# First attention half next to the second half on TensorE, in a gated cross-attention and FFN block

## The chip, the core and the metric

The kernel runs on one core of a Trainium2 chip (trn2). The metric is device microseconds (us) of one execution. The engines are named as in the profile: PE is TensorE's matmul, PEld its weight load, DVE is VectorE, ACT is ScalarE, POOL is GpSimd, SP is SyncE, whose queue issues the loads and the transposing DMAs.

## What is computed

The block takes 64 sequences of 64 tokens with 256 features, in float32. Cut to what matters:

```python
x = x + tanh(g_xattn[0]) * xattn(layernorm(x), ctx_2048, Wq, Wk, Wv)
x = x + tanh(g_ffn[0]) * ffn(layernorm(x), w_gate, w_up, w_down)

# xattn: 32 heads of 8 features; q, k, v are projections
q = rmsnorm(q); k = rmsnorm(k)
attn = softmax(einsum("bhnd,bhmd->bhnm", q, k) * 8 ** -0.5)
out = einsum("bhnm,bhmd->bhnd", attn, v)

# ffn: 256 -> 1024 -> 256
gated = silu(x @ w_gate.T) * (x @ w_up.T)
out = gated @ w_down.T
```

## The kernel before

**Tiling.** Two sequences (128 tokens) make a pair; there are 32 pairs, and four pairs make a group for the FFN. A float32 product of the projections and the FFN is made of three matmuls in a rounded type (high times high, high times low, low times high: lines 402 to 404), accumulated in one PSUM bank. The scores are matmuls of 64 rows with fp16 operands (line 459), and probabilities times values are float32 matmuls of 128 rows by 32 columns (line 474), four column strips side by side. Each of the 16 such calls of one half shows as two matmuls in the trace, so one attention half is 32 matmuls and 32 weight loads.

**Two halves.** `scores(pair, r)` and `attend(pair, r)` work on half of the heads, r = 0 or 1. `exps` on ACT turns the scores of a half into the probabilities `p32[:, r]`. `attend(pair, 0)` waits for the values (`v_taken`), for the pair before to have been normalised out of the output bank `o_ps` (`attn_done`), and for the first half's probabilities. `attend(pair, 1)` waits for the second half's. `take_oT` on ACT reads `o_ps` once both halves are counted in `pv_done`; `out_transposes` on PE turns the result back, and DVE normalises it and adds the residual.

**Slots.** The order of each engine is written out by hand. A fill with an order of its own comes first, and then `emit(s)` writes one slot for each s from 8 (`WRITTEN`) to 39; "slot 12" below is the one with s = 12. In a slot different pairs are at different stages: `s.back(1)` is projected, `s.back(2)` gets its scores, `s.back(3)` its output transposes, `s.back(4)` its second transposes for the FFN. Spread between these are six FFN pieces: "G" and "U" are gate and up products of one of eight hidden chunks (six matmuls of 512 columns), "D" half of a down product of one pair (twelve matmuls of 256 columns). The four slots of a group have, in turn: six D; two D and G0, U0, G1, U1; G2 to U4; G5 to U7.

**What a G or U piece sets off.** ACT takes a tanh of the gate bank (line 692), DVE multiplies it with the gate (line 937) and with the up bank (line 942), ACT rounds the product (line 696), POOL makes the remainder `h_lo` (line 1172). The pieces share three PSUM banks, so a piece waits until the one three pieces ahead of it has been read: `U` for line 937 of the chunk before (`gt_done`), `G` for line 942 of the chunk two before (`h_done`).

**What else runs in a slot.** The Newton steps for the q and k norms are on POOL (lines 1150 to 1157), then DVE scales q and k (line 866) and splits q, ACT and POOL split k (lines 675 and 1163), and SP issues three transposing DMAs (lines 322 and 331), which the scores of the next slot wait for. POOL also makes the reciprocal deviations of the layer norms (line 1142), which DVE's normalisations wait for (lines 832 and 912).

Of the kernel before, what the change touches and what calls it, by code (L numbers as in the profile page):

```python
# [113 lines left out]
def run(work, pair, *more):  # L114

    if pair.exists():
        work(pair, *more)
# [7 lines left out]
WRITTEN = FILL_PAIRS + 1  # L125
# [35 lines left out]
def flamingo_block(nc, x, ctx_in, g_attn, g_ffn, w_qkv, w_up, w_down, out):  # L161
# [8 lines left out]
    with stack:  # L170
# [225 lines left out]
        def _(pe):  # L396
# [208 lines left out]

            def emit(s):
                run(project, s.back(1), "qk")
                run(attend, s.back(3), 1)
                run(y_transposes, s.back(4))
                run(project, s.back(1), "v")  # L610
                ffn_piece(s.back(2), 0)
                run(out_transposes, s.back(3))
                run(transposes, s)
                run(scores, s.back(2), 0)
                ffn_piece(s.back(2), 1)
                ffn_piece(s.back(2), 2)
                run(scores, s.back(2), 1)
                run(attend, s.back(2), 0)
                ffn_piece(s.back(2), 3)
                ffn_piece(s.back(2), 4)  # L620
                ffn_piece(s.back(2), 5)

            fill()
            slots(emit)


# [649 lines left out]
```

## Time and profile before

| | us |
|---|---|
| median of 3 runs | 501.89 |
| the three runs | 501.14, 501.89, 502.23 |
| the profiled execution | 502.29 |
| its span, first to last instruction | 500.4 |

The profiled execution is one execution on its own, 0.40 us above the median; 1.89 us of its time lie outside the span. The profile gives for each engine the busy time, and for each idle stretch what ended it. Matmuls are pipelined, and their ends are modelled: from one matmul to the next, the start times are what counts.

### The profile page before, as it was taken

To read this page: it belongs to the slowest core of one execution; us is meant where nothing else is said; L and a number is where in the kernel's file an instruction comes from. 1 tells how busy PE (TensorE), PEld (TensorE's weight loads), DVE (VectorE), ACT (ScalarE), POOL (GpSimd) and SP (SyncE) were. 2 spreads that over 40 slices of the span, in tenths; PEclk is the share of its full clock that TensorE was granted. 3 is DMA by queue.
4 is the path that set the end of the run, shared out by engine and by line. 5 is a ranking of instruction groups with operands and counts; after the bars stand their busy time and mean duration, and the time that the engine had idled before them with its cause. 6 is when DMAs were issued, how large, how long until landed. Compare 5 with 4: busy or idle time off the path is not lost.

```text
span 500.4 us, 13852 instructions
## 1 busy us (share of the span) xinstructions
PE 463.1 (93%) x5504; PEld 396.0 (79%) x5504; DVE 345.7 (69%) x784; ACT 265.9 (53%) x586; POOL 308.0 (62%) x647
## 2 busy tenths in 40 slices
PE   2576778998999999999999999999999999999997
PEld 1465665777988898889988898889988898769887
DVE  5757867778578857787678867787678867754441
ACT  3546756656366635664466635765466635651340
POOL 1687775777567755777567755777567755732340
PEclk9869889999999999999999999999999999999999
DMA  6287866244474446335464446335463345320101
GB/s 189 85 149 129 147 116 150 54 85 88 85 127 86 71 64 114 74 64 86 85 127 85 79 56 114 78 62 86 85 128 65 64 57 89 59 32 1 43 0 43
DMA packets 117136, 42.58 MB, mean 85 GB/s; under 512 B 102992, under 2 KB 116304, under 8 KB 117072
## 3 DMA queue, kind: packets, MB, share of 16 engines
q1 hardware_dynamic: 112800, 37.50, 42.6%
q10 hardware_dynamic: 4272, 4.20, 2.6%
q8 instruction: 44, 0.72, 0.6%
q14 instruction: 20, 0.16, 0.1%
HBM read 12.32 MB, written 4.19 MB: 33 GB/s over the span
## 4 chain that ended last, share of the span: by engine, by line
PE 73%; POOL 7%; DVE 6%; DMA 5%; issue 3%; SPq 2%; ACT 2%; POOLq 0%; DVEq 0%; ACTq 0%
PE bank L402 21%; PE bank L404 19%; PE bank L403 19%; PE bank L474 5%; PE bank L459 4%; PE bank L484 2%; DMA kT<-kz 2%; PE bank L492 2%; POOL nt L1150 2%; DMA xbuf<-x 1%; POOL rqk L1157 1%; SPq L331 1%; POOL nt L1152 1%; POOL nt L1154 1%; PE bank L416 1%
## 5 line engine op out<-in xcount | busy, mean ns | idle before, releaser
L1172 POOL TENSOR_TENSOR h_lo<-hb,h_hi 128x512 fp32r<-128x512 f32 x64 | 83.3, 1302 | 54.1 <-ACT h_hi L696 53.5
L402 PE MATMUL bank<-yT_hi,wup_hi 128*128 128x512 f32 x256 | 105.2, 411 | 0.5 <-DVE hb L937 0.4
L403 PE MATMUL bank<-yT_lo,wup_hi 128*128 128x512 f32 x256 | 101.2, 395 | 0.0
L404 PE MATMUL bank<-yT_hi,wup_lo 128*128 128x512 f32 x256 | 101.1, 395 | 0.0
L402 PE MATMUL bank<-wdn_hi,h_hi 128*128 128x256 f32 x256 | 74.2, 290 | 0.1
L636 ACT ACTIVATE p<-bank 128x512 f32<-128x512 f32 x128 | 69.2, 596 | 7.9 <-PE bank L459 7.8
L404 PE MATMUL bank<-wdn_hi,h_lo 128*128 128x256 f32 x256 | 72.0, 281 | 0.0
L403 PE MATMUL bank<-wdn_lo,h_hi 128*128 128x256 f32 x256 | 71.9, 281 | 0.0
L1163 POOL TENSOR_TENSOR kz<-qk,kz 128x256 f16<-128x256 f32 x58 | 43.9, 776 | 44.0 <-ACT kz L675 44.0
L402 PE MATMUL bank<-wqkv_hi,tT_hi 128*128 128x256 f32 x192 | 60.0, 313 | 10.6 <-DVE tT_lo L838 5.9
L696 ACT ACTIVATE h_hi<-hb 128x512 fp32r<-128x512 f32 x64 | 40.3, 629 | 54.2 <-DVE hb L942 54.2
L937 DVE SCALAR_TENSOR_TENSOR hb<-hb,bank 128x512 f32<-128x512 f32 x64 | 43.2, 675 | 26.5 <-ACT hb L692 26.4
L692 ACT ACTIVATE hb<-bank 128x512 f32<-128x512 f32 x64 | 38.0, 594 | 41.9 <-PE bank L404 41.8
L402 PEld LDWEIGHTS bank<-yT_hi,wup_hi 128*128 128x128 f32 x256 | 48.0, 188 | 12.9 <-DVE hb L937 0.8
L404 PEld LDWEIGHTS bank<-yT_hi,wup_lo 128*128 128x128 f32 x256 | 48.1, 188 | 11.7
L403 PE MATMUL bank<-wqkv_lo,tT_hi 128*128 128x256 f32 x192 | 56.5, 294 | 0.0
L404 PE MATMUL bank<-wqkv_hi,tT_lo 128*128 128x256 f32 x192 | 56.4, 294 | 0.0
L403 PEld LDWEIGHTS bank<-yT_lo,wup_hi 128*128 128x128 f32 x256 | 48.1, 188 | 8.9
L402 PEld LDWEIGHTS bank<-wdn_hi,h_hi 128*128 128x128 f32 x256 | 48.3, 189 | 1.9 <-DVE hb L937 0.4
L402 PEld LDWEIGHTS bank<-wqkv_hi,tT_hi 128*128 128x128 f32 x192 | 39.0, 203 | 13.5 <-ACT tT_hi L642 6.4
L942 DVE TENSOR_TENSOR hb<-hb,bank 128x512 f32<-128x512 f32 x64 | 43.9, 685 | 7.2 <-PE bank L404 2.2
L403 PEld LDWEIGHTS bank<-wdn_lo,h_hi 128*128 128x128 f32 x256 | 48.4, 189 | 0.0
(73 smaller groups left out, 950.1 us busy)
## 6 DMA issues: line engine op xcount, KB each, us to landing
xbuf<-x SPq DMA_DIRECT2D x32, 128.0 KB, 3.3
cbuf<-ctx_in SPq DMA_DIRECT2D x32, 128.0 KB, 2.5
out<-obuf ACTq DMA_DIRECT2D x7, 512.0 KB, 3.8
stage<-w_up SPq DMA_DIRECT2D x4, 512.0 KB, 5.1
stage<-w_down SPq DMA_DIRECT2D x2, 512.0 KB, 4.5
kT<-kz SPq DMA_TRANSPOSE x58, 4.5
stage<-w_qkv SPq DMA_DIRECT2D x2, 384.0 KB, 4.3
out<-obuf ACTq DMA_DIRECT2D x4, 128.0 KB, 1.7
```

The lines of the kernel that those rows point to most:

```text
L402: mm(o, lh, rh, start=first, stop=False)
L403: mm(o, lh, rl, start=False, stop=False)
L404: return mm(o, ll, rh, start=False, stop=last)
L459: last = mm(o[:, tt, b, :], kT[rows, b, g, :], qT[rows, g, b, :], start=True, stop=True)
L474: last = mm(o_ps[32 * j:32 * j + 32, col:col + SEQ], vz[:, s.ring(2), t, b, :, :].rearrange("p a c -> p (a c)"), p32[:, r, u, tt * P + b * ...
L636: nc.scalar.activation(p32[:, r, u, :], s_ps[u][:, :], ACT.Exp, scale=SCALE).then_inc(S["p_done"], 1)
L692: nc.scalar.activation(hb[:, c % 3, :], ffn_bank(piece)[:, :], ACT.Tanh, scale=0.5).then_inc(S["tanh_done"], 1)
L696: nc.scalar.activation(h_hi[:, c, :], hb[:, c % 3, :], ACT.Copy).then_inc(S["h_hi_done"], 1)
L937: v.scalar_tensor_tensor(out=buf, in0=buf, scalar=1.0, in1=ffn_bank(piece)[:, :], op0=ALU.add, op1=ALU.mult).then_inc(S["gt_done"], 1)
L942: v.tensor_tensor(buf, buf, ffn_bank(piece)[:, :], ALU.mult).then_inc(S["h_done"], 1)
L1163: last = g.tensor_tensor(kz_rows(s, 1, a), k32(a), kz_rows(s, 0, a), ALU.subtract)
L1172: g.tensor_tensor(h_lo[:, c, :], hb[:, c % 3, :], h_hi[:, c, :].bitcast(F32), ALU.subtract).then_inc(S["h_lo_done"], 1)
```

## The change

In each slot from slot 9 on (`s.pair() > WRITTEN`), PE issues `attend(s.back(3), 0)` directly ahead of `attend(s.back(3), 1)`. It no longer issues `attend(s.back(2), 0)` behind the second scores of the slot before. So the first half of pairs 6 to 31 moves past three FFN pieces and the next slot's q and k projections. Nothing else changes; every matmul, wait and increment of the half is the same.

```diff
             def emit(s):
                 run(project, s.back(1), "qk")
+                if s.pair() > WRITTEN:
+                    run(attend, s.back(3), 0)
                 run(attend, s.back(3), 1)
                 run(y_transposes, s.back(4))
                 run(project, s.back(1), "v")
...
                 run(scores, s.back(2), 1)
-                run(attend, s.back(2), 0)
                 ffn_piece(s.back(2), 3)
                 ffn_piece(s.back(2), 4)
                 ffn_piece(s.back(2), 5)
```

## Rows read from the trace of the kernel before

**Rows 1.** The page: its head, the busy time of PE, the chain by engine.
```profile
span 500.4 us, 13852 instructions
PE 463.1 (93%) x5504; PEld 396.0 (79%) x5504; DVE 345.7 (69%) x784; ACT 265.9 (53%) x586; POOL 308.0 (62%) x647
...
PE 73%; POOL 7%; DVE 6%; DMA 5%; issue 3%; SPq 2%; ACT 2%; POOLq 0%; DVEq 0%; ACTq 0%
```

**Rows 2.** Windows: stretch, its length, busy time of each engine, clock, DMA share, GB/s.
```profile
121.00:430.00 309.00, 309.00 (x3802) 267.01 (x3802) 225.94 (x521) 174.67 (x394) 203.74 (x436) 1.00 0.48 84
...
172.80:186.92 14.12, 14.12 (x200) 13.40 (x204) 8.76 (x25) 6.06 (x15) 8.31 (x20) 1.00 0.47 66
```

**Rows 3.** Timeline of PE, slots 12 and 13: start, length, line, matmul, count.
```profile
148.68 0.41 PE L459 MATMUL bank<-qT,kT 64*128 64x64 f16 x16
149.02 0.50 PE L402 MATMUL bank<-yT_hi,wup_hi 128*128 128x512 f32 x1
149.35 0.40 PE L403 MATMUL bank<-yT_lo,wup_hi 128*128 128x512 f32 x1
...
151.69 0.40 PE L404 MATMUL bank<-yT_hi,wup_lo 128*128 128x512 f32 x1
152.02 0.41 PE L459 MATMUL bank<-qT,kT 64*128 64x64 f16 x16
152.36 0.65 PE L474 MATMUL bank<-p,vz 128*32 128x64 f32 x32
152.95 0.50 PE L402 MATMUL bank<-yT_hi,wup_hi 128*128 128x512 f32 x1
153.28 0.40 PE L403 MATMUL bank<-yT_lo,wup_hi 128*128 128x512 f32 x1
...
158.74 0.65 PE L474 MATMUL bank<-p,vz 128*32 128x64 f32 x32
159.32 0.44 PE L492 MATMUL bank<-ident,yn 128*128 128x128 f32 x2
```

**Rows 4.** Timeline of PE inside one half: those running at 152.59, and at 152.94.
```profile
152.36 0.43 PE L474 MATMUL bank<-p,vz 128*32 128x64 f32 x16
...
152.73 0.29 PE L474 MATMUL bank<-p,vz 128*32 128x64 f32 x7
```

**Rows 5.** Timeline of PE in the fill: a second half that follows a first directly.
```profile
44.51 0.65 PE L474 MATMUL bank<-p,vz 128*32 128x64 f32 x32 [0.60 <-ACT p L636]
```

**Rows 6.** Timeline of PE and SP: the last waits of PE with attention work.
```profile
114.88 3.22 SPq L331 DMA_TRANSPOSE kT<-kz  x2
...
116.43 0.44 PE L492 MATMUL bank<-ident,yn 128*128 128x128 f32 x2 [1.05 <-DVE yn L912]
...
120.59 0.41 PE L459 MATMUL bank<-qT,kT 64*128 64x64 f16 x16 [0.73 <-issue]
...
441.59 0.41 PE L459 MATMUL bank<-qT,kT 64*128 64x64 f16 x16 [0.83 <-DMA kT<-kz]
```

**Rows 7.** Line 331 between 112 and 121 us: its transposes from issue to landing.
```profile
DMA to landing us min/median/max: 3.8/4.1/4.3
```

**Rows 8.** Timelines of DVE and PE, slots 13 and 14.
```profile
166.01 0.41 PE L459 MATMUL bank<-qT,kT 64*128 64x64 f16 x16
...
166.03 0.69 DVE L866 TENSOR_TENSOR qk<-bank,rqk 128x512 f32<-128x512 f32 x1 [0.20 <-POOL rqk L1157]
...
168.38 0.65 DVE L937 SCALAR_TENSOR_TENSOR hb<-hb,bank 128x512 f32<-128x512 f32 x1
...
169.84 0.39 PE L402 MATMUL bank<-yT_hi,wup_hi 128*128 128x512 f32 x1
...
171.96 0.69 DVE L942 TENSOR_TENSOR hb<-hb,bank 128x512 f32<-128x512 f32 x1
...
175.49 0.41 DVE L832 TENSOR_SCALAR xn<-xbuf,mv,rstd 128x256 f32<-128x256 f32 x1 [0.51 <-POOL rstd L1142]
...
176.16 0.38 PE L413 MATMUL bank<-ident,xn 128*128 128x128 f32 x2
```

## The prediction, made before the change was built

> **What bounds the kernel.** I read the page first. PE is busy 93% of the span and holds 73% of the chain that ended last; no other engine is busy over 69% [rows 1]. A busy PE is not yet a bound, so I went to the windows: from 121 to 430 us, 309 of 500 us, PE is busy 309.00 us, at granted clock 1.00, with 267 us of weight loads beside it [rows 2]. In that stretch nothing makes PE wait; the other engines wait for it. What the change does to the time there is what it does to the distance from one matmul's start to the next.
>
> So the third view was PE's timeline of one slot, read by start times. It shows that time is lost where the shape of the matmul changes, not inside a run of equal ones. One attention half starts at 152.36, and the FFN's next matmul at 152.95: 0.59 us for the half. The second half of the slot after takes 0.58 (158.74 to 159.32) [rows 3]. Inside the half, the length of a matmul is 0.22, so the last of the 32 starts at 152.36 + 0.65 - 0.22 = 152.79. The 31 distances between take 0.43 us, 13.9 ns each, and the rest, 152.95 - 152.79 = 0.16 us, is the exit: the time from the last start of the half to the first start of another shape [rows 3, 4]. The change puts the two halves end to end, so one such exit of each pair may go. Last, I looked for stretches where PE does wait, since a gain in front of such a wait is lost.
>
> **The change, part by part.**
>
> *Taken out behind the second scores.* Before, three changes of shape follow each other: scores 152.02, half 152.36, FFN 152.95, and the FFN's second matmul at 153.28. The scores take 0.34 to the half's start. In the same slot the first scores go straight to an FFN piece: 148.68 to 149.02, also 0.34, and the FFN's second matmul comes 0.33 later in both places [rows 3]. So without the half between, scores and FFN keep their distances, and what goes is 152.36 to 152.95: **0.585 us**, the mean of 0.59 and 0.58.
>
> *Put in ahead of the second half.* No new change of shape: q and k projections go over to an attention half there as before, and y's transposes come behind it as before. What is added is 32 matmuls of the shape that follows them. If the seam is like the inside, that is 32 x 13.9 ns = **0.445 us**. The trace doesn't show this seam. Where halves lie together in the fill, a wait for `exps` stands between them [rows 5], so they don't price the seam. The bounds: the seam costs a step like any inside (0.014 us), or a whole exit again (0.16), and then the half costs 0.585 and nothing is gained. The two halves differ in the address of their operands only, and these change inside a half as well, between its groups of four column strips, without a gap. I take the low value.
>
> The page TensorEngine Tiling (Array Packing) of the Trainium skill says under Key Properties that a change of tiling mode, not of the tile alone, drains the engine. The exit of 0.16 us [rows 3, 4] agrees with it; by this rule the seam, which keeps the mode, would cost nothing, and the sum would be as below.
>
> *Per slot:* 0.585 - 0.445 = **0.14 us**.
>
> *Waits of the moved half.* It goes later by three FFN pieces and a projection, so what it waits for (values, first half's probabilities, the normalisation of the pair before) is further back than now, where PE doesn't wait for it either. Its increment of `pv_done` is used by `take_oT` and the values' copy on ACT, and both want the second half too, which stays behind it. It issues no DMA and passes no other queue; on PE it is moved past three FFN pieces and twelve projection matmuls.
>
> *What comes earlier and later.* From q and k's projections to the second scores, PE's work of a slot comes 0.445 us later after the slot's start; the three FFN pieces behind the scores come 0.585 sooner after them. The half was cover for the chains of these pieces. (a) The last piece of slot 13, a "U" at 169.84, waits for line 937 of the gate ahead of the scores, which ends at 168.38 + 0.65 = 169.03: 0.81 spare. That chain starts with line 866 at 166.03, released by POOL, as near as nothing to the second scores (166.01) [rows 8]. Were it fixed to the scores, 0.81 - 0.585 = 0.23 us would be left. (b) DVE's list then runs on, to line 942 of the last chunk at 171.96, and its lag behind PE grows by up to 0.585. ACT, POOL's `h_lo` and the reciprocal deviation follow, and on this waits line 832, whose end, 175.49 + 0.41 = 175.90, the transposes at 176.16 need [rows 8]. Spare now 0.26; these come 0.445 later themselves, so 0.26 + 0.445 - 0.585 = 0.12 us is left. Both are above nothing, by little. I cost them at nothing, with the bound that they fail by a few tenths in two of four slots. (c) The transposes of q and k are made from the slot's start, and the scores that need them come in the next slot after one half more: 0.445 - 0.14 = 0.30 more room.
>
> *How many slots count.* 26 pairs move, 6 to 31. At the start the bound is not PE. In slot 10 it waits 1.05 us for `yn`, and 0.73 us ahead of the first scores, where the profile names nothing. The two k transposes there take 3.22 us of SP from 114.88 on, so the second is issued at about 116.5, and with a landing of 3.8 to 4.3 us it is there at 120.3 to 120.8, against a start at 120.59 [rows 6, 7]. This chain runs over DVE, POOL and SP and doesn't hold the moved half, so pairs 6 and 7 gain nothing: 24 are left, and 24 x 0.14 = **3.4 us**. At the end, in slot 33, PE waits 0.83 us for a k transpose [rows 6]. Of that chain's way I know that slot 32, where it begins, starts earlier by the 22 pairs 8 to 29 (3.1) and by the half that is then still to come (0.445): 3.5. Inside slot 32 the chain can lose up to 0.445 again, where DVE takes an FFN product ahead of line 866 that now comes 0.445 later, so between 3.1 and 3.5, and I take 3.3. Pair 31 adds 0.14. The sum is again 3.4.
>
> **The sum.** The profiled execution, 502.29 us, less 3.4 is 498.9; the median of the runs is 0.40 below that execution, so 501.89 - 3.4 = **498.5 us**, 0.7% faster. A difference of 0.2% (1.0 us) is about what a measurement of this kernel can tell from none.
>
> **The rivals.**
>
> *The seam costs an exit.* If the exit belongs to the end of a half (its last write, its increment) and not to the change of shape, the two halves cost 0.585 each and the time stays: **501.9 us**. For it: no row shows a free seam. Against it: inside a half, the step from one group of four strips to the next, and from one pass over the columns to the next, costs nothing that the rows show [rows 4]. To it I add cases in which stalls eat the whole gain: 0.13 for within 1 us.
>
> *The cover is missed.* The spare of (a) or (b) is under what DVE and POOL vary by, and PE stalls some 0.2 us at two places of each four slots: 0.4 x 6 rounds = 2.4 us back, **500.9 us**; with half of that 499.7. For it: 0.12 and 0.23 are small beside a line whose length changes with its neighbours. Against it: a stall doesn't build up, since it holds up PE and gives DVE room. 0.15, counted as faster.
>
> *The run of small instructions is too long.* This is the way to slower. Two halves are 128 instructions in 0.9 us; the longest run of now is scores and a half, 96 in 0.8. Up to its end nothing slows: the last seven of it start within 0.06 us [rows 4]. Over a slot with many down products 404 instructions take 14.12 us, 35 ns each [rows 2], so that a supply of one instruction in 35 ns is sure; one in 7 ns, the pace inside a half, is shown for 96 in a row and not for more. If the other 32 came at rate r, they would cost 32 x (r - 7 ns): it decides against the change from r = 11.4 ns, gives +0.9 - 0.14 us a slot at 35 ns, **520 us**, and at 15 ns 24 x 0.12 more, **505 us**. Against it: exits after 96 instructions (0.59) and after 64 (0.58) are alike, so the supply was not near its end. 0.10.
>
> The page TensorE: Matmul & The Clock Gate of the Trainium skill gives, in the table of figures at its head, a queue of 64 entries for TensorE. By that, a run of 128 would outlast the queue; so would the 96 of now, which the trace shows at full pace.
>
> **How the numbers follow.** The forecast, 2.7 to 4.1 us gained (0.14 ± 0.03 a pair), has 0.58; a larger gain, below 497.6, 0.04. The missed cover has 0.15, no difference 0.13, slower 0.10. Faster by over 0.2% is 0.58 + 0.04 + 0.15 = 0.77. The range goes from 497.6, where the larger gain begins, to 501.5: it takes in the forecast, the missed cover and the nearer half of no difference, and leaves out 0.10 + 0.04 + 0.06. The forecast's own range is 497.8 to 499.2.
>
> **What would show it.** PE's timeline: 64 matmuls of line 474 in one run, some 1.03 us to y's transposes (1.17 if the seam costs an exit, more if the supply runs dry), and the second scores 0.34 ahead of an FFN piece. The windows: a slot of 13.85 instead of 13.99 us with PE still busy throughout. The waits between 121 and 430 us: none of PE; the missed cover would show as PE waiting for line 937 ahead of a "U" or for line 832 ahead of the transposes. The first scores of slot 10 should start at 120.6 as now. The prediction is wrong if the seam shows 0.16 us, or if those waits come to over 0.4 us per four slots.

## The result, and the profile after

The changed kernel has a median of 497.73 us (7 runs, 496.89 to 499.86); the kernel before 501.30 (7 runs, 500.91 to 502.23). The ratio is 0.993, with a 95% interval of 0.9917 to 0.9942: 0.7% faster, 3.57 us by the medians. The profiled execution took 498.78 us, against 502.29.

The page, with its head, the busy times and the chain by engine:

```profile
span 497.0 us, 13852 instructions
...
PE 459.7 (92%) x5504; PEld 394.9 (79%) x5504; DVE 344.4 (69%) x784; ACT 266.2 (54%) x586; POOL 307.8 (62%) x647
...
PE 75%; POOL 6%; DVE 5%; DMA 4%; issue 4%; SPq 2%; ACT 2%; POOLq 0%; DVEq 0%; ACTq 0%
```

The span is 3.4 us shorter, and so is PE's busy time, with the same 5504 matmuls [rows 1]. Waiting was not removed: the same instructions take less of PE's time. The windows of slots 12 to 14, from one pair's halves to the next's (columns as in [rows 2]):

```profile
144.09:157.94 13.85, 13.85 (x162) 11.38 (x161) 11.01 (x23) 8.72 (x20) 10.83 (x21) 1.00 0.40 77
157.94:171.79 13.85, 13.85 (x161) 11.39 (x160) 11.35 (x26) 9.15 (x20) 10.46 (x21) 1.00 0.49 75
171.79:185.80 14.01, 14.01 (x200) 13.37 (x199) 9.16 (x26) 6.19 (x15) 8.46 (x21) 1.00 0.40 74
```

PE is busy from end to end in each, as before, at the same clock (1.00). The one with many down products takes 14.01 for 14.12 [rows 2]. PE's timeline shows where it goes:

```profile
120.57 0.41 PE L459 MATMUL bank<-qT,kT 64*128 64x64 f16 x16 [1.00 <-issue]
...
144.09 1.10 PE L474 MATMUL bank<-p,vz 128*32 128x64 f32 x64
145.12 0.44 PE L492 MATMUL bank<-ident,yn 128*128 128x128 f32 x2
145.31 0.36 PE L402 MATMUL bank<-wqkv_hi,tT_hi 128*128 128x256 f32 x1
145.52 0.28 PE L403 MATMUL bank<-wqkv_lo,tT_hi 128*128 128x256 f32 x1
...
151.81 0.41 PE L459 MATMUL bank<-qT,kT 64*128 64x64 f16 x16
152.14 0.50 PE L402 MATMUL bank<-yT_hi,wup_hi 128*128 128x512 f32 x1
152.48 0.40 PE L403 MATMUL bank<-yT_lo,wup_hi 128*128 128x512 f32 x1
...
165.67 0.41 PE L459 MATMUL bank<-qT,kT 64*128 64x64 f16 x16
...
168.68 0.39 PE L404 MATMUL bank<-yT_hi,wup_lo 128*128 128x512 f32 x1
168.91 0.40 PE L402 MATMUL bank<-yT_hi,wup_hi 128*128 128x512 f32 x1
...
175.68 0.38 PE L413 MATMUL bank<-ident,xn 128*128 128x128 f32 x2
...
438.28 0.41 PE L459 MATMUL bank<-qT,kT 64*128 64x64 f16 x16 [0.64 <-DMA kT<-kz]
```

The two halves are one run of 64 matmuls, 144.09 to 145.12: 1.03 us. At 13.9 ns a step that is 63 steps (0.876) and one exit (0.16), so the seam between the halves, with a wait and an increment in it, costs one step like any other. Nor is it the change of PSUM bank that costs the exit: where one FFN piece follows another (168.68 to 168.91), PE goes over to another bank, with a wait and an increment, in the 0.23 us that is usual between two FFN matmuls. The second scores go straight to the FFN (151.81 to 152.14, 0.33), which keeps its 0.33 to 0.34 to the next matmul. From the second scores of slot 12 to those of slot 13 it is 13.86 us, against 13.99 [rows 3, 8]. At the ends, the first scores of slot 10 start where they did, and those of slot 33 at 438.28 instead of 441.59 [rows 6]: the distance between them fell from 321.00 to 317.71 us.

PE's own waits list nothing from 121 to 427 us. A short wait can hide there, since a matmul's modelled end covers it; it shows in the waits of the weight load. That view of the changed kernel from 125 to 427 us (total, times, longest) has one group:

```profile
PEld bank L459 <- issue: 9.7, 38, 0.4
```

These 38 are weight loads of the scores; the kernel before has the same group, 9.4 us in 37, and no other. No weight load waits for DVE in this view. DVE's timeline gives the two spares of the prediction (lines behind the edit have moved by one, so 937 is 938 here and 832 is 833):

```profile
167.88 0.66 DVE L938 SCALAR_TENSOR_TENSOR hb<-hb,bank 128x512 f32<-128x512 f32 x1
...
175.00 0.42 DVE L833 TENSOR_SCALAR xn<-xbuf,mv,rstd 128x256 f32<-128x256 f32 x1 [0.52 <-POOL rstd L1143]
```

(a) The gate ends at 167.88 + 0.66 = 168.54, and the "U" that needs it starts at 168.91: 0.37 us to spare. (b) Line 833 ends at 175.42 and the transposes start at 175.68: 0.26.

### The profile page after: what moved, and what is told of

Its sections match the earlier page's. It is cut to its first block, busy times and chain, and to the rows that moved or that the text cites. A ratio compares the mean times of both kernels' runs of the same rounds, so it can differ in the third digit from the quotient of the medians.

```text
span 497.0 us, 13852 instructions
## 1 busy us (share of the span) xinstructions
PE 459.7 (92%) x5504; PEld 394.9 (79%) x5504; DVE 344.4 (69%) x784; ACT 266.2 (54%) x586; POOL 307.8 (62%) x647
## 4 chain that ended last, share of the span: by engine, by line
PE 75%; POOL 6%; DVE 5%; DMA 4%; issue 4%; SPq 2%; ACT 2%; POOLq 0%; DVEq 0%; ACTq 0%
PE bank L402 22%; PE bank L404 19%; PE bank L403 19%; PE bank L474 5%; PE bank L459 4%; PE bank L484 2%; PE bank L492 2%; DMA kT<-kz 2%; SPq L331 1%; POOL nt L1153 1%; POOL nt L1155 1%; POOL nt L1151 1%; PE bank L413 1%; PE bank L416 1%; DMA stage<-w_qkv 1%
## 5 line engine op out<-in xcount | busy, mean ns | idle before, releaser
L404 PEld LDWEIGHTS bank<-wdn_hi,h_lo 128*128 128x128 f32 x256 | 48.4, 189 | 0.0
```

The lines of the kernel that those rows point to most:

```text
L404: return mm(o, ll, rh, start=False, stop=last)
```

## The experiments

Two questions were open. Is the gain the exit between two shapes of matmul, or something else that went with the move? And if it is the shape, can more be had of it? The diffs are against the changed kernel, where nothing else is said.

### The changed kernel again

No edit.

> The changed kernel itself, run again beside the others. All theories: 497.7 us, ratio to the kernel before 0.993. Its runs spread from 496.9 to 499.9, wider than those of before; if that spread belongs to the kernel, it is seen here again.

Measured: 497.81 us (497.16 to 500.12), ratio 0.9948 (0.9928 to 0.9968). Its profiled execution took 497.16 us, 1.62 less than the one above. Nearly all of that is there early: the first scores of slot 10 start at 118.98 instead of 120.57. From there to the first scores of slot 33 it takes 317.78 us, against 317.71. So between these two executions the middle of the kernel repeats to 0.1 us, and the fill differs by 1.6; distances inside the middle measure better than medians. The spread of the runs is seen again (3.0 us); the kernel before, beside it, has 2.4 in 11 runs.

What doesn't repeat are the two spares. Timelines of DVE and PE:

```profile
166.32 0.66 DVE L938 SCALAR_TENSOR_TENSOR hb<-hb,bank 128x512 f32<-128x512 f32 x1
167.24 0.39 PE L402 MATMUL bank<-yT_hi,wup_hi 128*128 128x512 f32 x1
...
173.43 0.41 DVE L833 TENSOR_SCALAR xn<-xbuf,mv,rstd 128x256 f32<-128x256 f32 x1 [0.52 <-POOL rstd L1143]
174.01 0.40 PE L413 MATMUL bank<-ident,xn 128*128 128x128 f32 x2
```

(a) is 167.24 - 166.98 = 0.26 us here, for 0.37 above, and (b) 174.01 - 173.84 = 0.17, for 0.26. Within each execution they repeat from group to group to 0.02 us.

### The halves apart again, in the same slot

```diff
-                run(project, s.back(1), "qk")
                 if s.pair() > WRITTEN:
                     run(attend, s.back(3), 0)
+                run(project, s.back(1), "qk")
                 run(attend, s.back(3), 1)
```

> The first half goes to the same slot as in the change, but ahead of the projections of q and k, so that twelve matmuls stand between the halves. It has left the FFN pieces, and every wait is as far back as in the change; only the seam is gone. Theory (the gain is the exit that goes away at the seam, 0.14 us a pair): the gain is gone, 501.3 us or within 1 us of it, two runs of 32 matmuls with 0.58 us each. Rival (the gain comes from moving the half away from the scores and the FFN, by what other engines wait for): 497.7 us as with the change.

Measured: 505.75 us (503.84 to 506.78), ratio 1.0092 (1.0074 to 1.0110), slower than both numbers expected, and than the kernel before by 4.75 us. PE is busy for 309.00 of the 309.00 us from 121 to 430, and no weight load waits for another engine. PE's timeline:

```profile
141.05 0.39 PE L403 MATMUL bank<-yT_lo,wup_hi 128*128 128x512 f32 x1
141.28 0.40 PE L404 MATMUL bank<-yT_hi,wup_lo 128*128 128x512 f32 x1
141.60 0.65 PE L474 MATMUL bank<-p,vz 128*32 128x64 f32 x32
142.19 0.39 PE L402 MATMUL bank<-wqkv_hi,tT_hi 128*128 128x256 f32 x1
142.41 0.28 PE L403 MATMUL bank<-wqkv_lo,tT_hi 128*128 128x256 f32 x1
142.53 0.28 PE L404 MATMUL bank<-wqkv_hi,tT_lo 128*128 128x256 f32 x1
```

A half on its own between wide products pays three times. The distance to it is 0.32 where two FFN matmuls are 0.23 apart: 0.09. It ends with an exit, 0.16 less the step of 0.014 that it replaces: 0.14 to 0.15. And the first product behind it is 0.22 from its second instead of 0.12: 0.10. Together some 0.33 us. From the times: (505.75 - 497.81)/24 = 0.33. The theory counted the exit alone, so it missed too; its rival fell, since nothing waits and the gain is gone. In the kernel before, the half stood behind the scores, which pay the way in and the slow first product in any case; so there it cost only 0.14.

A change of shape, in what follows, is a step in PE's order between tiles of 128*128 (products and transposes), 128*32 (halves) and 64*128 (scores). The kernel before has seven in a slot: into and out of the second half, into and out of the first scores, into the second scores, on to the first half, and out of it. The changed kernel has six, and this one eight.

### y's transposes between the halves

```diff
                     run(attend, s.back(3), 0)
-                run(attend, s.back(3), 1)
                 run(y_transposes, s.back(4))
+                run(attend, s.back(3), 1)
```

> The changed kernel with the two y transposes between the halves; the halves are still in one slot, 0.2 us apart. Theory, with the count of the changes of shape put right (after 6 a slot, before 7, the run with q and k's projections between the halves 8, which cost 7.9 us more than the change, 0.33 a slot): 8 here too, and the same price if the price hangs on the shape alone, 497.8 + 7.9 = 505.7 us. Rival (the price hangs on going over to the rounded type of the products; the transposes are of the halves' own plain type): only the exit of 0.14 us is paid, 24 x 0.14 = 3.4, 501.2 us. Rival 2 (the halves need only be near each other, not adjacent): 497.8 us.

Measured: 505.60 us (505.11 to 505.81), ratio 1.0085 (1.0072 to 1.0099). The count above was made before this run, and the 505.7 worked out for 8 changes held. PE's timeline:

```profile
144.40 0.65 PE L474 MATMUL bank<-p,vz 128*32 128x64 f32 x32
144.99 0.44 PE L492 MATMUL bank<-ident,yn 128*128 128x128 f32 x2
145.35 0.65 PE L474 MATMUL bank<-p,vz 128*32 128x64 f32 x32
145.94 0.38 PE L402 MATMUL bank<-wqkv_hi,tT_hi 128*128 128x256 f32 x1
146.16 0.28 PE L403 MATMUL bank<-wqkv_lo,tT_hi 128*128 128x256 f32 x1
```

What stands between the halves here is two transposes in plain float32, not products in the rounded type, and the price is the same as with q's and k's projections between. So it isn't enough for the halves to be in the same slot, and the exit doesn't hang on the type of the neighbour: a half takes 0.59 us here, to float32 transposes and to products alike. What the two runs have in common is the change of shape between the halves.

The sum is made up in another way, though. The exit is again 2 x 0.59 - 1.03 = 0.15. The way from the transposes into the second half costs 0.17 (144.99 to 145.35, where the changed kernel goes on to the products in 0.19). And the first product behind the second half is 0.22 from its second, where behind the transposes of the changed kernel it is 0.21 (145.31 to 145.52): almost nothing more. A first product is slow behind float32 transposes too, whose tile is the same 128*128, so that term is not the price of a change of shape alone, and that the two sums are equal is in part chance.

### The change from slot 23 on only

```diff
-                if s.pair() > WRITTEN:
+                if s.pair() > LATE:
                     run(attend, s.back(3), 0)
...
                 run(scores, s.back(2), 1)
+                if s.pair() < LATE:
+                    run(attend, s.back(2), 0)
```

LATE is 22, so 12 pairs move.

> The kernel before up to slot 22, the change from there on: the first half of pairs 20 to 31 moves, 12 of the 24 that count. Theory (the gain is made pair by pair): half of it, 499.4 us, and slots of 13.99 us up to slot 22 and of 13.85 behind it where only gate and up products run. Rival (the gain is made at one place, the start or the end): 501.0 us if at the start, 497.8 us if at the end.

Measured: 500.32 us (499.13 to 501.91, 12 runs) beside 501.46 (17 runs), ratio 0.9981 (0.9969 to 0.9992): 1.1 us by the medians, short of the 1.7 expected. PE's timeline (line numbers are one up in the middle):

```profile
120.64 0.41 PE L460 MATMUL bank<-qT,kT 64*128 64x64 f16 x16 [0.62 <-issue]
...
285.10 0.65 PE L475 MATMUL bank<-p,vz 128*32 128x64 f32 x32
...
298.63 1.10 PE L475 MATMUL bank<-p,vz 128*32 128x64 f32 x64
...
439.80 0.41 PE L460 MATMUL bank<-qT,kT 64*128 64x64 f16 x16 [0.66 <-DMA kT<-kz]
```

From slot 10 to slot 33 it is 439.80 - 120.64 = 319.16 us, 1.84 less than before and 1.45 more than with the whole change. The halves are single until the switch and joined behind it. So the gain is made pair by pair, over the pairs that move. Why the medians show 0.7 less than the trace isn't settled; the runs of one kernel lie up to 3.7 us apart.

### A first half issued twice

```diff
                 if s.pair() > WRITTEN:
+                    run(attend, s.back(3), 0, False)
                     run(attend, s.back(3), 0)
```

The added copy writes the same values and counts nothing.

> The changed kernel with the first half's matmuls issued twice in each slot, the same values written again, so that 96 matmuls and 96 weight loads stand in one run. Theory (a further half of the same shape costs its inside alone, 0.445 us, and 24 slots count): 24 x 0.445 = 10.7 us more, 508.4 us. Rival 1 (a seam costs an exit): 24 x 0.585 = 14.0 more, 511.8 us. Rival 2 (a long run of small instructions outruns the supply): above 512 us, and the distances inside the run grow from 13.9 ns towards its end.

Measured: 509.09 us (507.93 to 511.66), ratio 1.0164 (1.0140 to 1.0188). PE's timeline:

```profile
130.35 1.55 PE L474 MATMUL bank<-p,vz 128*32 128x64 f32 x96
131.82 0.44 PE L493 MATMUL bank<-ident,yn 128*128 128x128 f32 x2
```

96 matmuls take 1.47 us, 0.44 more than 64 do, which is the predicted 0.445 of a half with a free seam. With the weight loads that is 192 instructions at 7.7 ns each, and nothing slows towards the end. The median is 0.7 us above the 508.4 expected; in the profiled execution, the slowest of the five, PE waits 1.72 us ahead of slot 33's first scores, against 0.64 with the change. The rival of the long run falls at one and a half times the length that the change makes. The page TensorE: Matmul & The Clock Gate of the Trainium skill gives in the table at its head a queue of 64 entries; by that alone such a run could have outlasted it, and in this trace no sign of that shows.

### Both halves directly ahead of the first scores

If changes of shape are the price, one of the six can go by putting the halves next to the scores. PE's order:

```diff
                 run(project, s.back(1), "qk")
-                if s.pair() > WRITTEN:
-                    run(attend, s.back(3), 0)
-                run(attend, s.back(3), 1)
                 run(y_transposes, s.back(4))
                 run(project, s.back(1), "v")
                 ffn_piece(s.back(2), 0)
-                run(out_transposes, s.back(3))
-                run(transposes, s)
+                if s.pair() > WRITTEN:
+                    run(attend, s.back(3), 0)
+                run(attend, s.back(3), 1)
                 run(scores, s.back(2), 0)
                 ffn_piece(s.back(2), 1)
+                run(out_transposes, s.back(3))
+                run(transposes, s)
```

The lists of ACT and DVE were put in the order in which their inputs now come.

> Both halves go directly ahead of the first scores; the output and input transposes go behind the next FFN piece, and ACT's and DVE's lists are put in the order that follows. The halves then leave to the scores instead of to transposes, and the scores come from the halves instead of from transposes: one change of shape less. Theory (each change of shape costs 0.1 to 0.16 us on a busy PE): 24 x 0.1 to 0.16 = 2.4 to 3.8 us less than the change, 494 to 495.3 us. Rival (ACT and DVE get what they need too late in the slot; the scores, 0.5 us earlier, wait for the k transpose, or the transposes for the copy of the values): PE shows waits in each slot, and the time is 497.7 us or more.

Measured: 511.67 us (510.97 to 514.38), ratio 1.0222 (1.0200 to 1.0244). The waits of PE from 121 to 430 us (total, times, longest):

```profile
PE bank L459 <- DVE yT_lo L919: 8.6, 10, 0.9
PE bank L459 <- issue: 2.7, 2, 1.4
PE bank L459 <- DMA kT<-kz: 0.3, 1, 0.3
```

A slot without a wait took 13.79 us (scores at 120.43 and 134.22), where the same slot takes 14.00 with the change and 13.92 in its repeat, so the shapes gave what was forecast or a little more. But 11.6 us of waits came with it, and the view of the weight loads has 15 more, 4.7 us, for line 938.

### The same, with y's remainder earlier on DVE

```diff
-                run(first_norm, s)
                 run(y_lo, s.back(4))
+                run(first_norm, s)
```

The diff is against the run above.

> The run with the halves ahead of the first scores, and on DVE the y remainder ahead of the first normalisation instead of behind it, since the first scores waited for that remainder 0.85 us in two of four slots. There the slots without a wait took 13.79 us where those of the change take 13.93. Theory (5 changes of shape a slot instead of 6): 0.14 us in each of 24 slots, 3.4 us, less a wait of 0.28 us for a k transpose in one slot of four: 494.5 to 496.2 us. Rival (the scores now come before other things too, and the wait moves to the next of them): 497.8 us or more, with waits of PE ahead of the scores.

Measured: 508.00 us (507.12 to 509.42), ratio 1.0139 (1.0118 to 1.0161). The waits of PE:

```profile
PE bank L459 <- issue: 6.4, 6, 2.1
PE bank L459 <- DMA kT<-kz: 2.0, 4, 0.7
PE bank L402 <- DVE hb L938: 0.2, 1, 0.2
```

The wait for line 919 is gone, and 8.4 us of it stand at the same matmul for the k transposes. The view names them in 2.0 us; that the 6.4 us under "issue" are theirs too is inferred. In the weight loads' view line 938 has 5.3 us in 16, about what it had in the run above. The theory missed, and its rival, the next wait in the line, was right.

### Halves and scores one FFN piece later

```diff
                 ffn_piece(s.back(2), 0)
+                ffn_piece(s.back(2), 1)
...
                 run(attend, s.back(3), 1)
                 run(scores, s.back(2), 0)
-                ffn_piece(s.back(2), 1)
                 run(out_transposes, s.back(3))
-                run(transposes, s)
                 ffn_piece(s.back(2), 2)
                 run(scores, s.back(2), 1)
+                run(transposes, s)
```

The diff is against the run above; ACT's and DVE's lists follow it.

> The halves stay directly ahead of the first scores, and both go behind the second FFN piece of the slot, so that the scores come 1 us later in the slot than in the change instead of 0.5 us earlier; the input transposes go behind the second scores, and ACT's and DVE's lists follow. That gives the k transposes, whose lateness took the place of the y remainder's in the run before, the room that they lacked. Changes of shape: 5 a slot. Theory (each is worth 0.14 us on a busy PE): 497.8 - 24 x 0.14 = 494.4 us, with room for a wait to 495.5, slots of 13.79 and 13.71 us. Rival (DVE's list, dense behind the scores, gets the input remainder on top and lets the gate products come late): 497.8 us or more, with waits of PE for lines of DVE.

Measured: 505.40 us (504.63 to 505.71), ratio 1.0075 (1.0057 to 1.0093). The wait for the k transposes is gone. The waits of PE from 121 to 430 us have one group left, and ACT's and PE's timelines one of its cases:

```profile
PE bank L484 <- ACT oT L682: 7.9, 21, 0.4
...
148.15 0.60 ACT L682 ACTIVATE oT<-bank 128x512 f32<-128x512 f32 x1 [1.86 <-PE bank L474]
...
148.80 0.65 PE L484 MATMUL bank<-ident,oT 128*128 128x128 f32 x4 [0.38 <-ACT oT L682]
```

ACT's copy of `o_ps` takes 0.60 us, and only the scores (0.34) stand between the halves and the transposes that need it: 0.38 in each of 21 slots. Four slots took 56.68 us with 54.90 us of PE's work.

### The v projection as cover

```diff
                 run(scores, s.back(2), 0)
+                run(project, s.back(1), "v")
                 run(out_transposes, s.back(3))
```

Against the run above; the projection leaves its place ahead of the first FFN piece.

> The last run with the v projection moved from ahead of the FFN pieces to behind the first scores, so that it covers ACT's copy of the output, which the output transposes waited 0.38 us for in each slot. That run's four slots took 56.68 us with 54.90 us of work of PE in them; the change's take 55.64. Theory: four slots come to 54.9 us, 0.18 a slot under the change, 24 x 0.18 = 4.4 us, 493.4 us. Rival (the copy of the values, the input transposes or the gate products are late next, and the wait moves there): 497.8 us or more, with waits of PE in each slot.

Measured: 498.14 us (496.73 to 499.09), ratio 0.9936 (0.9917 to 0.9956), the time of the changed kernel. Yet in the middle four slots take 54.86 us (135.63 to 190.49), where the changed kernel takes 55.64. The gain of the middle is lost at both ends. Slot 11's projections start at 130.06 us, with the change at 128.67 (127.00 in the repeat); among PE's waits ahead of them is one of 1.90 in slot 10's projection. From slot 32's projections to the end it is 77.38 us, for 76.15, with waits for ACT's copy in slots 33 and 34 (0.38 and 0.72).

### That order in slots 11 to 31 alone

```diff
+            def emit(s):
+                (beside if BESIDE[0] <= s.pair() <= BESIDE[1] else apart)(s)
```

`beside` is the order of the run above, `apart` that of the changed kernel, on all engines; BESIDE is (11, 31).

> The order of the last run in slots 11 to 31 alone; slots 8 to 10 and from 32 on keep the order of the change. The last run took 54.86 us for four slots in the middle, as forecast, and yet 498.1 us: it lost the gain at the two ends, where PE waits for other things. Theory: the ends cost what they cost with the change, and 21 slots gain 0.19 us each, 4.0 us: 493.8 us. Rival (going over from one order to the other costs a stall at each end): 495 to 498 us.

Measured: 495.59 us (494.39 to 495.99), ratio **0.9884 (0.9858 to 0.9909)**. It beats both kernels: 5.7 us under the kernel before, and by the medians 2.1 to 2.2 under the changed kernel, of 4.0 that were expected. The time lies in the rival's range, but not for the rival's reason: from 121 to 430 us PE is listed without a wait, also where one order goes over to the other. PE's timeline:

```profile
120.69 0.41 PE L460 MATMUL bank<-qT,kT 64*128 64x64 f16 x16 [0.77 <-issue]
...
160.60 1.10 PE L475 MATMUL bank<-p,vz 128*32 128x64 f32 x64
161.64 0.41 PE L460 MATMUL bank<-qT,kT 64*128 64x64 f16 x16
...
168.12 0.39 PE L405 MATMUL bank<-yT_hi,wup_lo 128*128 128x512 f32 x1
168.42 0.50 PE L403 MATMUL bank<-yT_hi,wup_hi 128*128 128x512 f32 x1
168.75 0.40 PE L404 MATMUL bank<-yT_lo,wup_hi 128*128 128x512 f32 x1
...
435.11 0.41 PE L460 MATMUL bank<-qT,kT 64*128 64x64 f16 x16 [0.58 <-DMA kT<-kz]
```

The halves go over to the scores like the exit that was there (1.04 from first half to scores), and one change of shape is gone. From slot 10 to slot 33 it is 314.42 us, 3.3 less than with the change. The rest of the 4.0 can be seen in the weight loads' waits from 125 to 427 us, where, beside one of "issue" ahead of the halves (3.7 us in 10), a group stands that the changed kernel doesn't have (lines 980 and 403 are 938 and 402 there):

```profile
PEld bank L403 <- DVE hb L980: 1.3, 4, 0.3
```

Four times a "U" has to wait for its gate. At 168.42 it shows in the starts alone: 0.30 from the matmul ahead and 0.33 to the next, where 0.23 is usual. In these four slots the scores come 14.02 us after those of the slot before, and 13.75 in the fifth of their kind: 4 x 0.27 = 1.1 us. Between 3.3 by the trace and 2.2 by the medians lies the fill, which this version doesn't change; it isn't settled.

## Why the prediction was right

It gave 498.5 us (497.6 to 501.5); the median is 497.73, inside the range, near its lower end and 0.07 under the forecast's own 497.8 to 499.2. The mechanism was right in its main steps; one side reading, (c), was not.

*The bound.* PE with no wait in the middle, and time lost where shapes change: shown. Orders with 5, 6, 7 and 8 changes of shape in a slot, each without a long wait in the middle, came to 495.59 (in 21 slots), 497.73, 501.30 and 505.6 to 505.75 us. The changes don't all cost the same: from seven to six it is 0.14 us a slot, from six to eight 0.33, and from six to five 0.19 (54.86 for 55.64 us in four slots).

*The seam.* 1.03 us for the joined halves, as forecast; 1.17 would have been a second exit. The page TensorEngine Tiling (Array Packing) of the Trainium skill, under Key Properties, has a change of tiling mode drain the engine, and not a change of tile. The runs agree: the same 32 matmuls cost 0.445 next to their kind and 0.78 (0.445 + 0.33) alone between wide products.

*Per slot.* 0.14 forecast. The scores of slots 12 and 13 moved together by 13.99 - 13.86 = 0.13.

*The pairs that count.* 24 x 0.14 = 3.4, of it 3.1 to 3.5 up to slot 33's scores. Measured 321.00 - 317.71 = 3.29. From there to the end of the span it is 58.7 us, for 58.8. What slot 10 waits for was read rightly: in the kernel before, its second k transpose was issued at 116.2 (not 116.5) and landed 0.1 us ahead of the scores. That pairs 6 and 7 gain nothing agrees with scores at 120.59 and 120.57, but the equal starts are partly luck: in this execution the k transposes were issued from 114.17 on, 0.7 us earlier, and took 4.6 to 4.9 us to land, for 3.8 to 4.3 [rows 7]; in the repeat the scores start 1.6 earlier. So this step is weakly borne out.

*The waits.* Neither spare ran out. The forecasts, 0.23 us for (a) and 0.12 for (b), were meant as the worst case, and are a little under what was left: 0.37 and 0.26 in one execution, 0.26 and 0.17 in the other. The rival of the missed cover was a real place. It came four times, at the gate of (a), when the next 0.19 us of a slot were taken out. (c) failed: it gave the transposes of q and k 0.30 us more room, counted from the slot's start, but line 866, with which their making starts on DVE, comes 9.08 us after the projections of slot 13 instead of 8.78 (165.53 - 156.45 and 166.03 - 157.25). From there to the first scores of slot 14 it is 10.68 us, for 10.66 before (176.21 and 176.69). No term of the sum hung on it.

*The size.* The gain was 3.57 us by the medians, 3.51 by the profiled executions and 3.4 by the spans, with 3.4 forecast; in the repeat it was 3.2 (501.00 - 497.81). The 0.8 us by which the median lies under 498.5 is the base: the 501.89 of three runs became 501.30 with seven, which is 0.6 of it.

*The rivals.* The exit at the seam and the long run both fall, the one by the 1.03 us, the other by the 96 in 1.47 us.

## What to carry to other kernels

Where PE is busy all the time, read the distances between starts at each change of matmul shape, and put runs of one shape, or of shapes that pay for the same border, next to each other. Price a run of small matmuls by its neighbours: taking one away from beside another small run saves its exit alone, while placing one between wide products costs the way in, the exit and a slow first product, here 0.33 us. Once the slot is shorter, look at the weight loads' waits and not at PE's alone, and use the new order only in the slots where its chains are covered.

## What the runs showed of the hardware

A detour of 32 narrow matmuls between wide ones cost 0.33 us beyond its steps, over twice the exit that the kernel before shows; the second experiment was the first place to see it alone.

A matmul that waits a little shows no idle time on PE. In the last version four weight loads waited up to 0.3 us, PE was listed without a wait, and a slot took 0.27 us more.

In the changed kernel the k transposes land 3.9 to 6.1 us after their issue (median 4.4, from 121 to 430 us). Late landings reach PE: in the profiled execution slot 26's first scores come 0.17 us late (14.05 us after those of the slot before, 13.88 in the others of its kind), 0.09 us after a landing of 6.1 us, and in the repeat the same slot's wait 0.20 us.
